# Key masks from GpSimd to VectorE, edge destinations from VectorE to ScalarE, one bias product for the tokens

### What does this kernel compute?

```python
# tokens: two tanh layers, a squared diagonal core, two tanh layers, a strided convolution
for i in range(n):
    out = jnp.tanh(out @ W_out[n - 1 - i] + b_out[n - 1 - i])      # the last one adds b_out[0]
...
# first attention, 8 heads of 8 columns, plus a bias to each key
scores = jnp.einsum('bihd,bjhd->bhij', q, k) / jnp.sqrt(hd) + col_bias[None, :, None, :]
attn = jax.nn.softmax(scores, axis=-1)
out = jnp.einsum('bhij,bjhd->bihd', attn, v).reshape(B, N, D) @ Wo + bo
...
# graph attention inside the first expert stage: sums over edges by destination
ee = jnp.exp(e - e_max[dst])
denom = jax.ops.segment_sum(ee, dst, num_segments=M)
agg = jax.ops.segment_sum(h[src] * alpha[:, :, None], dst, num_segments=M)
```

### What does the change do?

`km` gets four places and VectorE fills all four of a group in `build`, behind `values` and ahead of `total` of the last pair; GpSimd keeps only the placing of the input. The destinations' 128x144 matrix is made by ScalarE as relu(d - d (column - place)^2) from two activations, with a ring of four buffers between them; three small operations on VectorE prepare the negated columns. The token bias is loaded four times side by side and added by one product of 512 columns ahead of the four weight products.

```diff
@@ -1010,7 +1010,7 @@
         raw = chip.sb("c_raw", [128, 4, D], ctx=ctx)
         sel_rows = chip.sb("c_sel_rows", [D, 8], ctx=ctx)
         w = chip.sb("c_w", [128, 4, 128], ctx=ctx)
-        last_b = chip.sb("c_last_b", [1, 128], ctx=ctx)
+        last_b = chip.sb("c_last_b", [1, SEQ, 128], ctx=ctx)
         ones = chip.sb("c_ones", [1, T_IN], ctx=ctx)
         bias = chip.sb("c_bias", [128, 3], ctx=ctx)
         core = chip.sb("c_core", [128, 1], ctx=ctx)
@@ -1026,7 +1026,7 @@
             r = slice(h * D, (h + 1) * D)
             loads += [(raw[r, 0:2, :], wi.rearrange("n i o -> i n o")), (raw[r, 2, :], wo[1]), (raw[r, 3, :], wo[0]),
                       (bias[r, 0:2], bi.rearrange("n d -> d n")), (bias[r, 2:3], bo[1].unsqueeze(1)),
-                      (last_b[:, r], bo[0].unsqueeze(0)), (core[r, :], a["L0_tok_core_diag"].unsqueeze(1))]
+                      (last_b[:, :, r], bc(bo[0].unsqueeze(0).unsqueeze(0), [1, SEQ, D])), (core[r, :], a["L0_tok_core_diag"].unsqueeze(1))]
         pp = [[ctx.enter_context(nc.psum_tensor(f"c_p{s}{k}", [128, 512], F32)) for k in range(2)] for s in range(STREAMS)]
         sem = lambda n: nc.alloc_semaphore(f"c_{n}")
         eyes, armed, banded, own = sem("eyes"), sem("armed"), sem("banded"), sem("own")
@@ -1095,10 +1095,10 @@
                         elif step <= 3:
                             last = pe.matmul(p[:, 0:N], w[:, step - 1, :], src, start=True, stop=True)
                         elif step == 4:
+                            pe.matmul(p[0:T_IN, :], ones[:, :], last_b[:, :, :].rearrange("o q d -> o (q d)"), start=True, stop=False)
                             for q in range(SEQ):
-                                out = p[0:T_IN, q * 128:(q + 1) * 128]
-                                pe.matmul(out, z[:, s, 1, q * T_IN:(q + 1) * T_IN], w[:, 3, :], start=True, stop=False)
-                                last = pe.matmul(out, ones[:, :], last_b[:, :], start=False, stop=True)
+                                last = pe.matmul(p[0:T_IN, q * 128:(q + 1) * 128], z[:, s, 1, q * T_IN:(q + 1) * T_IN], w[:, 3, :],
+                                                 start=False, stop=q == SEQ - 1)
                         else:
                             for par in range(2):
                                 last = pe.matmul(p[:, 0:SEQ * D].rearrange("p (i d) -> p i d", d=D), band[:, par, :],
@@ -1355,7 +1355,7 @@
     w, we, tgt = weights
     with ExitStack() as ctx:
         sb = lambda n, shape, dt=F32: chip.sb(f"a0_{n}", shape, dt, ctx=ctx)
-        km = sb("km", [D + 1, 2, HEADS, 128])
+        km = sb("km", [D + 1, PER, HEADS, 128])
         key_bias(nc, chip, a, tgt, we, km[D:D + 1, :, :, :], norm_programs(nc, chip, "a0n", chip.H))
         tr = Turner(nc, chip, "a0", ctx)
         q, kk = sb("q", [D + 1, 2, GC]), sb("k", [D, 2, GC])
@@ -1400,31 +1400,10 @@
             step(pool.memset(vmask[ROWS:128, 1:HEADS:2], 1.0))
             tr.add_ones(pool)
 
-            def build(g, v, k):
-
-                pool.wait_ge(moved, 2 * (g + 1))
-                pool.wait_ge(scored, g * PER + (k - 1 if k >= 2 else 0))
-                pool.tensor_tensor(km[0:D, k % 2], bc(kk[:, v, k * 128:(k + 1) * 128].unsqueeze(1), [D, HEADS, 128]),
-                                   bc(headrow[:, :].unsqueeze(2), [D, HEADS, 128]), ALU.mult).then_inc(built, 1)
-
-            def group(g, v, place=True, last=False):
-                build(g, v, 2)
-                build(g, v, 3)
-                if place:
-                    tr.place(pool, g + 2)
-                if not last:
-                    build(g + 1, 1 - v, 0)
-                    build(g + 1, 1 - v, 1)
-
             tr.place(pool, 0)
             tr.place(pool, 1)
-            build(0, 0, 0)
-            build(0, 0, 1)
-            with pool.Fori(0, GROUPS // 2 - 1) as it:
-                group(2 * it, 0)
-                group(2 * it + 1, 1)
-            group(GROUPS - 2, 0, place=False)
-            group(GROUPS - 1, 1, place=False, last=True)
+            with pool.Fori(0, GROUPS - 2) as it:
+                tr.place(pool, it + 2)
 
         @block.tensor
         def _(pe):
@@ -1449,7 +1428,7 @@
                 pe.sem_inc(chip.apart, 1)
                 for b in range(2):
                     last = pe.matmul(sp2[k % 2][b * ROWS:(b + 1) * ROWS, :], q[:, v, (2 * k + b) * ROWS:(2 * k + b + 1) * ROWS],
-                                     km[:, k % 2, :, b * ROWS:(b + 1) * ROWS], start=True, stop=True)
+                                     km[:, k, :, b * ROWS:(b + 1) * ROWS], start=True, stop=True)
                 last.then_inc(scored, 1)
 
             def flip(g, k):
@@ -1586,6 +1565,14 @@
                 dve.tensor_tensor(e[:, k % 2], s, bc(m[:, k % 2, :].unsqueeze(2), [128, HEADS, ROWS]),
                                   ALU.subtract).then_inc(centred, 1)
 
+            def build(g, v):
+
+                dve.wait_ge(moved, 2 * (g + 1))
+                dve.wait_ge(scored, g * PER)
+                for k in range(PER):
+                    dve.tensor_tensor(km[0:D, k], bc(kk[:, v, k * 128:(k + 1) * 128].unsqueeze(1), [D, HEADS, 128]),
+                                      bc(headrow[:, :].unsqueeze(2), [D, HEADS, 128]), ALU.mult).then_inc(built, 1)
+
             def total(g, k):
                 dve.wait_ge(exped, g * PER + k + 1)
                 dve.tensor_reduce(den[:, k, :], e[:, k % 2], AX_X, ALU.add).then_inc(summed, 1)
@@ -1601,6 +1588,7 @@
                 total(g, 2)
                 if not last:
                     values(g + 1, 1 - v)
+                    build(g + 1, 1 - v)
                 total(g, 3)
                 dve.wait_ge(summed, (g + 1) * PER)
                 chain.link(dve.reciprocal(den[:, :, :], den[:, :, :]))
@@ -1616,6 +1604,7 @@
 
             dve.wait_ge(masks, 8)
             values(0, 0)
+            build(0, 0)
             centre(0, 0)
             with dve.Fori(0, GROUPS // 2 - 1) as it:
                 group(2 * it, 0)
@@ -2102,6 +2091,7 @@
         iota_t, before = sb("iota_t", [128, PAIRS]), sb("before", [128, 128], BF16)
         ident = sb("ident", [128, 128], BF16)
         lv, d, s_, bd, bs, q1, col = (sb(n, [128, FIRST]) for n in ("lv", "d", "s", "bd", "bs", "q1", "col"))
+        minus_col, minus_d = sb("minus_col", [128, FIRST]), sb("minus_d", [128, FIRST])
         with ExitStack() as inner:
             ind, cum = (sb(n, [128, PAIRS, FIRST], F32, inner) for n in ("ind", "cum"))
             cnt, base, rank = sb("cnt", [128, PAIRS], BF16, inner), sb("base", [128, PAIRS], F32, inner), sb("rank", [128, FIRST], F32, inner)
@@ -2157,6 +2147,9 @@
                 whole(link, dve, A(col), A(rank), 1.0 / 128, -64.5 / 128)
                 link(dve.scalar_tensor_tensor(A(q1), A(col), -128.0, A(rank), ALU.mult, ALU.add))
                 link(dve.scalar_tensor_tensor(A(col), A(col), 1.0, A(lv), ALU.add, ALU.mult))
+                chain.step(dve.tensor_scalar(A(minus_col), A(col), -1.0, None, ALU.mult))
+                link(dve.tensor_tensor(A(d), A(d), A(lv), ALU.mult))
+                chain.step(dve.tensor_scalar(A(minus_d), A(d), -1.0, None, ALU.mult))
                 link(dve.tensor_scalar(A(lv), A(lv), -1.0, 1.0, ALU.mult, ALU.add))
                 link(dve.tensor_tensor(left[:, W + ROWS:W + ROWS + FIRST], A(ck), A(lv), ALU.mult))
 
@@ -2166,13 +2159,14 @@
                 pe.wait_ge(consts, 3)
                 pe.matmul(px[:, 0:PAIRS], before[:, :], cnt[:, :], start=True, stop=True).then_inc(before_us, 1)
 
-        DEPTH, BATCH = 8, 8
+        DEPTH, BATCH, RING = 8, 8, 4
         hot_q, moved = sb("hot_q", [128, DEPTH, 128], F16), sb("moved", [128, DEPTH, 2, SLOTS], F16)
         pp = ctx.enter_context(nc.psum_tensor("k_pp", [128, 512], F32))
         tp = [ctx.enter_context(nc.psum_tensor(f"k_tp{u}", [128, BATCH, 128], BF16)) for u in range(2)]
         sem = lambda n: nc.alloc_semaphore(f"k_{n}")
-        marked, sent, listed, hotted, flipped, kept = (
-            sem(n) for n in ("marked", "sent", "listed", "hotted", "flipped", "kept"))
+        apart = sb("apart", [128, RING, SLOTS], F16)
+        marked, distant, dated, sent, listed, hotted, flipped, kept = (
+            sem(n) for n in ("marked", "distant", "dated", "sent", "listed", "hotted", "flipped", "kept"))
         block = ctx.enter_context(nc.Block())
 
         @block.vector
@@ -2182,9 +2176,7 @@
                 if c >= DEPTH:
                     dve.wait_ge(sent, c - DEPTH + 1)
                 dve.tensor_scalar(hot_q[:, u, :], iota_h[:, :], q1[:, one], None, ALU.is_equal)
-                for k, val in enumerate((s_, d)):
-                    last = dve.tensor_scalar(moved[:, u, k, :], iota_s[:, :], col[:, one], val[:, one], ALU.is_equal, ALU.mult)
-                last.then_inc(marked, 1)
+                dve.tensor_scalar(moved[:, u, 0, :], iota_s[:, :], col[:, one], s_[:, one], ALU.is_equal, ALU.mult).then_inc(marked, 1)
             dve.wait_ge(sent, FIRST)
```

(16 more changed lines are left out.)

### What does the profiler show before the change?

One profiled execution on the slowest core, in us unless ns is written; L12 is line 12 of the kernel. 1 busy time (PEld: TensorE's weight loads), 2 busy tenths in 40 slices (PEclk: granted clock), 3 DMA queues, 4 the chain that ended last, 5 costly groups with the idle time before them and its releaser, 6 DMA issues. The chain is left out here.

```text
span 1632.8 us, 20346 instructions
## 1 busy us (share of the span) xinstructions
PE 1078.9 (66%) x6924; PEld 583.9 (36%) x6983; DVE 930.6 (57%) x2721; ACT 466.0 (29%) x770; POOL 245.5 (15%) x275
## 2 busy tenths in 40 slices
PE   3961999910366760354448687828778689778896
PEld 1640554400011550232213354614545443244432
DVE  2326444469999837766364343547676554534543
ACT  0311333300000600000035344313332247534574
POOL 1011333300000057777000000010000000000000
PEclk7765999955555665555569698656788799889998
DMA  3500000010000011111000210020000000000001
GB/s 57 114 0 0 1 0 0 1 52 0 0 1 0 1 17 8 9 9 9 1 1 0 47 12 0 1 52 1 1 0 0 1 1 1 1 1 1 1 1 26
DMA packets 35513, 17.56 MB, mean 11 GB/s; under 512 B 29536, under 2 KB 34656, under 8 KB 34912
## 3 DMA queue, kind: packets, MB, share of 16 engines
q1 hardware_dynamic: 26764, 13.93, 4.0%
q0 software_dynamic: 4640, 1.48, 1.4%
q10 hardware_dynamic: 4020, 1.02, 0.4%
HBM read 14.96 MB, written 1.46 MB: 10 GB/s over the span
## 5 line engine op out<-in xcount | busy, mean ns | idle before, releaser
L2271 POOL DMA_INDIRECT es_gs<-g_table,e_psrc x144 | 147.1, 1022 | 43.8 <-issue 43.8
L2414 PE MATMUL es_cp<-e_turned_hot 128*128 128x128 bf16 x272 | 67.3, 426 | 65.5 <-DVE e_turned_hot L2331 65.5
L2200 PE MATMUL k_pp<-k_moved,k_hot_q 128*128 128x288 f16 x168 | 70.8, 421 | 59.6 <-DVE k_moved L2186 59.6
L117 PE MATMUL a_spare<-zeros 128*128 128x512 bf16 x258 | 80.3, 399 | 9.9 <-PEq L1241 6.2
L2331 DVE TENSOR_SCALAR e_turned_hot<-es_digits 128x136 bf16<-128x136 bf16 x512 | 58.5, 206 | 33.6 <-PE es_cp L2414 33.6
L2214 ACT COPY e_turned_hot<-k_tp 128x1024 bf16<-128x1024 bf16 x18 | 18.2, 1013 | 207.6 <-PE k_tp L2207 207.6
L2414 PEld LDWEIGHTS es_cp<-e_turned_hot 128*128 128x128 bf16 x272 | 40.0, 149 | 91.3 <-DVE e_turned_hot L2331 66.1
L1855 DVE SCALAR_TENSOR_TENSOR m_conv<-m_raw,m_cw,m_conv 128x504 f32<-128x504 f32 (+2 forms) x96 | 70.6, 735 | 3.4
L1407 POOL TENSOR_TENSOR a_km<-a_k,a_headrow 64x1024 f32<-64x1024 f32 x32 | 59.9, 1890 | 64.3 <-ACT a_k L1533 60.5
L2393 ACT ACTIVATE es_vals<-es_e 128x48 f32<-128x48 f32 x12 | 2.9, 243 | 196.1 <-DVE es_e L2339 196.1
L2200 PEld LDWEIGHTS k_pp<-k_moved,k_hot_q 128*128 128x128 f16 x168 | 17.5, 104 | 112.7 <-DVE k_moved L2186 112.7
(11 more groups left out here) (673 smaller groups left out, 2525.6 us busy)
## 6 DMA issues: line engine op xcount, KB each, us to landing
a_tgt<-in_L_attn_edge_index SPq DMA_DIRECT2D x2, 2048.0 KB
es_gs<-g_table,e_psrc POOLq DMA_INDIRECT x144, 2.5
k_ends<-in_L_ffn_edge_index SPq DMA_DIRECT2D x2, 1024.0 KB
fd_wide<-m_bounce SPq DMA_DIRECT2D x2, 1024.0 KB, 9.4
L_w<-in_L_ffn_W SPq DMA_DIRECT2D x6, 256.0 KB, 4.4
out_dram<-H SPq DMA_DIRECT2D x2, 504.0 KB
c_xs<-in_x ACTq DMA_DIRECT2D x4, 250.0 KB
c_xs<-in_x SPq DMA_DIRECT2D x4, 250.0 KB
```

The costliest lines, as they stand in the source:

```text
L117: pe.matmul(bank[:, :], chip.zeros16[:, 0:128], chip.zeros16[:, :], start=True, stop=True)
L2200: pe.matmul(pp[:, 0:2 * SLOTS], hot_q[:, u, :], moved[:, u].rearrange("p k s -> p (k s)"), start=c == 0, stop=c == FIRST - 1).then_inc(sen ...
L2271: pool.indirect_dma_start(out=gs[:, c, :], out_offset=None, in_=table, in_offset=bass.IndirectOffsetOnAxis(ap=psrc[:, c:c + 1], axis=0), b ...
L2414: last = pe.matmul(cp[:, 0:128], hot_l[:, 0, :, c], hot_l[:, 1, :, c], start=False, stop=False, skip_group_check=True)
```

### How fast was the old version?

| what | value |
| --- | --- |
| runs | 1641.88 us median of 3 (1634.16 to 1642.37) |
| the profiled execution | 1634.59 us, its span 1632.8 us |
| busy | TensorE 1078.9 us (66%), VectorE 930.6 (57%), ScalarE 466.0 (29%), GpSimd 245.5 (15%) |
| token stage, 10 to 110 us | granted clock 0.71; bias products 22.0 us in 64 records, last weight products 21.4 us in 64 |
| first attention, 165 to 325 us | TensorE 147.27 us busy, VectorE 74.61, ScalarE 54.58, GpSimd 62.30; clock 0.99 |
| `km` on GpSimd | 32 operations of 1890 ns; TensorE waited for them 3.7 us in 7 waits |
| copies of the key bias into `km` | 4, taking 2.69 us to issue, from 151.99 us; the stage's own work starts at 156.29 us |
| one column of the edge sort | VectorE 241, 305 and 305 ns; TensorE's product 421 ns |
| ScalarE from SBUF, no tile as bias | 243 ns for 128x48, 631 ns for 128x512 |

### What was expected?

It took the VectorE and ScalarE chain to bound the first attention and ScalarE the marking loop. Attention +18, marking +9, small operations 1 and tokens -7 summed to +21: 1663 us, between 1638 and 1682.

### Faster or slower?

Run time went up by 2.4%.

The changed kernel takes 1674.89 us (median of 4 runs, 1660.05 to 1682.69) against 1638.02 us before (4 runs): a ratio of 1.0235, 95% interval 1.0184 to 1.0285, or 37 us more. The profiled execution has a span of 1674.9 us, 42.1 us more than before.

| stretch | before | after | difference |
| --- | --- | --- | --- |
| start to the issue of the first copy of the key bias (tokens, search for the bias) | 151.99 | 127.15 | -24.8 |
| from there to the attention's first operation | 4.30 | 6.84 | +2.5 |
| the first attention, to the load of the edges | 178.1 | 229.9 | +51.8 |
| edge lists, to the first mark | 92.7 | 93.4 | +0.7 |
| marking loop | 104.2 | 118.8 | +14.6 |

The account below looks back on a forecast made before the run.

Parts of the forecast that it names:

- The attention with its copies of the key bias: First attention: seven groups about 13 us, first maximum 2 to 3, four more key bias copies 2.7; together about +18.
- the tokens: Token stage: three products' fixed cost saved, about 0.9 us in each of eight streams, -7 us.
- the attention's chain: First attention: four VectorE builds take 4.5 us, next maximum 1.8 us later, everything behind it too; about 13 in seven groups.
- the first maximum: Start of the first attention: the first maximum comes 2 to 3 us later.
- GpSimd did not set the pace before: First attention: the chain through VectorE and ScalarE, not GpSimd, sets the length of a group.
- The marking loop: Marking loop: ScalarE's two activations per column, 0.63 to 0.72 us, become the limit; 106 to 121 us, about +9.
- strongest case for a faster kernel: Marking loop: ScalarE hides bias and scale reads, pair 0.45 us, loop loses 28, time 1626; chance of over 0.5% faster 0.13.
- The other copies of the key bias: Ahead of the first attention: four more copies of the key bias issue, another 2.7 us.
- the small operations of the edge sort: Beside the marking loop's +9: 1 us for the small operations.

### Why the forecast of 1663 us lay near the time, and two of its terms did not

The forecast was 1663 us, 21 us slower than the 1641.88 us measured before it; the kernel took 1674.89, 37 us slower than the 1638.02 us timed with it. The direction and the places were right, but that the sum came near is luck: two of its terms missed in opposite directions. The attention with its copies of the key bias was forecast at +18 us and cost 54 in the trace; the tokens were forecast at -7 and gained 22 by the medians. With the tokens at -7 the kernel would have taken about 1690 us, an estimate from these figures, and the forecast's range ended at 1682.

The main cause of the slowdown is the first attention, 51.8 us longer in the trace (178.1 to 229.9 us), and some 40 us of that are TensorE's clock. With the attention alone put back, the rest of the change makes the kernel faster than before: 1625.5 us, ratio 0.9929 (0.9905 to 0.9954).

The forecast traced the attention's chain correctly: four builds on VectorE stand ahead of the division, use up the 2.37 and 1.06 us that VectorE had waited there, and delay the next maximum by 1.8 us, and the exponential, the output copy and the closing products with it. It priced that at about 13 us for seven groups, and 2 to 3 more for the first maximum. With eight filler products in each group, put where TensorE waits, the attention takes 189.9 us: 11.8 more than before, 1.6 to 1.7 in each of six groups and 2 at the stage's start and end, so that this part was priced a little high. The step that failed is the one after: the forecast had no term for TensorE's clock, and added the delay as if the clock stayed at 0.97. In the change the closing products wait 1.86 us for the copy, and behind four of five such waits the granted clock falls from 1.0 (2.4 GHz) to 0.5 (1.2 GHz); groups of 27 to 32 us alternate with groups of 22.5 to 23.2. The fillers alone, with VectorE's order and work unchanged, brought the kernel from 1674.89 to 1638.83 us.

On this the Trainium skill, page "TensorE: Matmul & The Clock Gate", section "Loop structure matters more than you think", says that it is the loop nest which decides whether the products run at the upper clock, and shows a loop whose long wait for DMA between products takes the clock down to half. By that rule a new wait in every group can be paid in clock too. The trace agrees in four of five places, with a wait that is for ScalarE and lasts 1.85 to 1.86 us: the closing products take 1.08 us where the clock holds and 1.94 us where it has fallen at the end of the wait; in the fifth place it held.

That VectorE's added 37 us of work is not the cost is shown by moving two of the four builds behind the next group's first maximum: the work on VectorE is the same (114.20 against 114.09 us) and the attention is back at 180.2 us, the kernel at 1631.9.

That GpSimd did not set the pace before was right as well. The 3.7 us in seven waits, given with the profile before as time that TensorE waited for the masks, are GpSimd's waits for TensorE's scores; none of TensorE's waits in that stretch is for the masks.

The tokens' single bias product was forecast at -7 us, as three products' fixed cost in each of eight streams, with a product of 128 columns split into 0.43 us for its columns and 0.29 fixed at the lower clock. It is worth three times that: alone it took the kernel from 1636.03 to 1614.32 us. No run shows that split. At clock 1.0 a product of 512 columns takes 1.05 us to the next start, which is 0.26 for 128 columns, and the weight products follow one another 0.27 us apart, so that next to nothing of their time there is fixed. Two things were missed. At nearly the same clock a stream's step fell from 3.3 to 2.1 us, since the weight products are 0.27 us apart once no bias product stands between them, and not 0.41; over eight streams that is 9.6 us, an estimate from these figures. And with the alternating products gone, the clock, which had fallen to 0.5 in both passes of the step, stays at 1.0, so that the step's 5.7 us streams are gone as well and the band products behind it take 380 ns in the median and not 616. Why the clock fell there is not shown.

The marking loop was forecast at +9, with ScalarE as the new limit at 0.63 to 0.72 us for a column. It is ScalarE, at 0.71 us, and the loop is 14.6 us longer (104.2 to 118.8). The term was mis-sized by taking the middle of its own range, 114 us: the square takes 0.31 us to the next start, as forecast (0.3), and the relu 0.40, where the forecast had 0.37. The forecast's strongest case for a faster kernel, a pair at 0.45 us, did not come. The Trainium skill, page "ScalarE: Activation LUTs", section "What ACT_TABLE_LOAD costs", gives 186 ns plus 0.833 ns for an element, 93 ns more for each bias or scale read from a tile, and an overlap of 93 ns between neighbours. For 144 elements an estimate by that page is 399 and 492 ns, and 0.71 us for the pair. The trace agrees: 398 and 491 ns, and 118.8 us for 168 columns.

The other copies of the key bias cost 2.5 us, as forecast (2.7), and the small operations of the edge sort 0.7 (1).

### What carries over to other kernels?

An engine's idle time just ahead of an operation that others wait for is all the room that there is at that place: 4.6 us of work put where VectorE had 3.4 us to spare delayed the chain by 1.6 to 1.7 us in each group even where the clock held, while the same work cut in half and put into two such waits cost 2 us over the whole stage. Where a chain through another engine gets longer in a loop that holds TensorE's clock up, price the loop at the lower clock too, as one of the cases. And before such a change is judged as a whole, time its parts: here one gained 22 us and two lost more.

### What did the runs show of the hardware?

The clock can fall while TensorE is recorded as busy without a break. In the token step of the kernel before, between 83 and 91 us, it was busy 8.00 of 8.00 us, with f32 products of 128 columns, every second one with a single row as its weights, and the clock was 0.98 in the first half and 0.50 in the second. With the same bias in one product of 512 columns, the four weight products behind it ran at 1.00.

At clocks of 0.98 and 1.00, an f32 product of 128 columns took 0.41 us to the next start when each was followed by a bias product into the same place, and 0.27 when the next one wrote another place. Whether it is the place or the change between weights of 128 rows and of one row that costs the 0.14 us was not tried.

A loop with the same instructions in every turn can swing between two lengths with its clock: in the changed attention, groups of 22.5 to 23.2 us alternated with groups of 27 to 32 us in which the clock had fallen. Waits of TensorE of 1.85 to 1.86 us were followed by the fall in four places of five; in the fifth the clock held at 1.0 for the whole next group of 22.5 us.
